# A four-stage hybrid of attention layers on one core: an order string for each engine, shared last score pieces, and first loads in smaller groups

### Which function is being tuned?

```python
qkv = x @ qkv_w + qkv_b
attn = jnp.einsum('bqc,bkc->bqk', q * scale, k)
attn = attn + rel_h[..., :, None] + rel_w[..., None, :]     # layers 0 and 1
attn = jax.nn.softmax(attn, axis=-1)
out = jnp.einsum('bqk,bkc->bqc', attn, v)
x = shortcut + (out @ proj_w + proj_b)
...
h = jax.nn.gelu(xn2 @ fc1_w + fc1_b, approximate=False)
x = x + (h @ fc2_w + fc2_b)
```

### What was edited?

Each of the three engines gets a class of strings of its own, and all strings are written anew; a run's pieces are the same on the three, in another order against the side chains, and only TensorE's strings have fillers. Layers 3 and 4 take the second scores of their last two units in one score piece: 8 pieces per run in place of 9. The fillers (W) played by TensorE over the kernel go from 148 to 124: 107 to 77 in loop a, 41 to 47 in loop b. At the start, TensorE, VectorE and ScalarE wait for the identity, the norm's columns and the row masks only; the rows of the first image are loaded apart from those after, the weights of layer 0 go through ScalarE's queue, and a one-element exponential is run early on ScalarE. Waits for the other loads move to their first use.

```diff
-    def __init__(self, name, scale, rel=0, pad=False, causal=False, merge=False):
+    def __init__(self, name, scale, rel=0, pad=False, causal=False, merge=False, late=False):
...
+        if late:
+            seconds = [[]] * lag + [[k] for k in range(n - 2)] + [[n - 2, n - 1]]
...
-L3 = Attn("l3", D ** -0.5)
-L4 = Attn("l4", HD ** -0.5)
+L3 = Attn("l3", D ** -0.5, late=True)
+L4 = Attn("l4", HD ** -0.5, late=True)
...
-START_A = "SnSnSnTnSnSnSnTSnSVSnSTSnSVSnV"
-WITH_A1_L0 = "SScWcScTcScWWScScTccScSVcScScWTWcWcSccSVScccVccc"
-WITH_A1_L1 = "ScScTWSccSTWcWScVTcccScccScVcWcVWcccccccc"
-WITH_A2 = "ScSTcWSccTSWcWSVcTSccScVcV"
-WITH_A3_L2 = "ScScTWSccTSWcnVScWTcWnSWcnSVnnnnVnnWnn"
-WITH_A3_L0 = "SccScSWTcSWWnWcSWncScTcnSnSnSnSVSTnnSnSVnnV"
-PLAIN = "SnSnWTSnWSWTSWSVTSWSVSWV"
-WITH_B1_NEXT = "nSncSncTSncnWnScWTScSVTcSncSVScnVcnWcc"
-WITH_B1_HIDDEN = "nScnhSchTSchWhScWTScSVTcSncWSVScnVcnWcc"
-WITH_B2_HIDDEN = "SchShTShcWhScTScSVTScSVScV"
-WITH_B2_NEXT = "ScnSnTSncWnScTScSVTScSVScV"
...
-TILE_ORDER = "ccPcMcMcMcMcMcM" + "rM" * 7 + "M" * (TILES - 15) + "nnMM"
...
+class TensorOrder:
+
+    START_A = "SnnSSWnWWTnnSSnSnSnTSSSnSnVTSWSVVn"
+    WITH_A1_L0 = "SScWcSTccSWSccScSTcccScVScScTWccWScSVSccccVccc"
+    WITH_A1_L1 = "ScScTWScTcSWSccVTSccWccccScVccWVcccccccc"
+    WITH_A2_L1 = "ScScTScTcScSVcTScVSccVc"
+    WITH_A2_L2 = "ScScTWScTSWcSccVcScTcSVVc"
+    WITH_A3_L2 = "ScWSWcTWSccScTWVScnWnTcSWnSVnnnnVcnnnn"
+    WITH_A3_L0 = "SccScccWSTSWScSnncWTcnSnSnSnSVSTnnnSnSVnV"
+    PLAIN = "SnSWWSnWTWSWWnWTSWWWSVSTSWVV"
+    WITH_B1_NEXT = "SncScnnSTcnnWnScWTScScVTScSVcVncWWcncn"
+    WITH_B1_HIDDEN = "ScnnhcShSTchWhSWTcScScTVSWWcSVcVnWcncnc"
+    WITH_B2_HIDDEN = "ShcShShTchScTScSVSTcScVV"
+    WITH_B2_NEXT = "SncSnTScnScTSccSVnSTcSVV"
+    TILE_ORDER = "PcMccMccrcMcMMrMMMMMrrMcMMMMrMrMMMMMMrMMMMMMMMMMMMMMMMMnn"
+
+
+class VectorOrder:
+
+    START_A = "nSSnSnTnnSSnSnTSSnVnSnnVSVSSTS"
+    WITH_A1_L0 = "SSccSTccScScScTcScccSScSVccTccScSVSccccVcc"
+    WITH_A1_L1 = "ScScTSccTScSTcScccScccccVcccccccccVV"
+    WITH_A2_L1 = "ScSTcSccTSccSTSVccVVcSc"
+    WITH_A2_L2 = "ScSTccSVcSTcccSVcVSTcSc"
+    WITH_A3_L2 = "ScSTScccVTScSSVVnTccnnnnnnnSnnnc"
+    WITH_A3_L0 = "ScccSSTcScncSnSccnSTnSSnVSnSSSTnnnnVnV"
+    PLAIN = "SSSTSSTSSnSTnnVVV"
+    WITH_B1_NEXT = "nSccnnSnSTncScnTSVcScnnSTcVccncVSc"
+    WITH_B1_HIDDEN = "hnncSShTcScSTcShcVVhSVScTcncSnnccc"
+    WITH_B2_HIDDEN = "ScShSVhhTcchSTcSSVTccVSS"
+    WITH_B2_NEXT = "ScSccSTcnnSnVcVSTSTVnSSc"
+    TILE_ORDER = "PcMcccMccMcMrMMMcMMrrMrrMMrMMMrMMMMMMMMMMMMMMMMMMMMMMnMnM"
+
+
+class ScalarOrder:
...
+    START_A = "SnnSSTnnTSSnSnSnSTSSnSnVVnSSnV"
+    WITH_A1_L0 = "ccSScccSSSTcTScSccScccVccSScScSTcScVcccVcc"
+    WITH_A1_L1 = "cSTScSccScScTVTScccccccSccVVcccccccc"
+    WITH_A2_L1 = "SccScSccTSTVSccSVSTccVc"
+    WITH_A2_L2 = "SccccScSSScTSVccTTSVcVc"
+    WITH_A3_L2 = "cSVcSVccnTSSScTTcncSnnnSnVnnncnn"
+    WITH_A3_L0 = "cSSnSTcncccSScTTVSccnSnSSnnSSnnnnSSnVV"
+    PLAIN = "SnnSSTSSVSTVTnSSV"
+    WITH_B1_NEXT = "ScTSncSncnnnSTcScScVnScTVScVcncncn"
+    WITH_B1_HIDDEN = "STnchhnccShhTSSTcVSccVcSScSncnncVc"
+    WITH_B2_HIDDEN = "cSShhhcSThScVcSScTSScTVV"
+    WITH_B2_NEXT = "ncnSTcnSnSTcVccSScSTSSVV"
+    TILE_ORDER = "PMcMcrccccMMcMcrMrMMMrMrMMMMMMrrMMMMMMMMMMMMMMMMMMMMMnnMM"
...
-    run(q, L0, 1, WITH_A1_L0, c=a1(q, 0))
-    run(q, L1, 0, WITH_A1_L1, c=a1(q, 1))
-    run(q, L1, 1, WITH_A2, c=a2(q, 0))
-    run(q, L2, 0, WITH_A2, c=a2(q, 1))
-    run(q, L2, 1, WITH_A3_L2, c=a3(q, 0), n=first(q, 0) if more else None)
+    run(q, L0, 1, plans.WITH_A1_L0, c=a1(q, 0))
+    run(q, L1, 0, plans.WITH_A1_L1, c=a1(q, 1))
+    run(q, L1, 1, plans.WITH_A2_L1, c=a2(q, 0))
+    run(q, L2, 0, plans.WITH_A2_L2, c=a2(q, 1))
+    run(q, L2, 1, plans.WITH_A3_L2, c=a3(q, 0), n=first(q, 0) if more else None)
...
-        loads_qkv = even([(ident[:, :], a["ident"]), (cols[:, :, :], a["cols"]), (one16[:, :], a["one16"]), (keyed[:, :], a["keyed"]), (halves[:, :], a["halves"]), (wts["l0"], a["lw0"])])
+        loads_first = even([(ident[:, :], a["ident"]), (cols[:, :, :], a["cols"]), (halves[:, :], a["halves"])])
+        loads_qkv = even([(wts["l0"], a["lw0"])])
+        loads_keys = [(one16[:, :], a["one16"]), (keyed[:, :], a["keyed"])]
...
-            sp.dma_start(xall[:, 0:TT, :], tokens[:, 0:TT, :]).then_inc(ld_x, 16)
-            for dst, src in loads_qkv:
+            sp.dma_start(xall[:, 0:2, :], tokens[:, 0:2, :]).then_inc(ld_x, 16)
+            for dst, src in loads_first:
+                sp.dma_start(dst, src).then_inc(ld_first, 16)
+            for dst, src in loads_keys:
                 sp.dma_start(dst, src).then_inc(ld_qkv, 16)
+            sp.dma_start(xall[:, 2:TT, :], tokens[:, 2:TT, :]).then_inc(ld_x1, 16)
...
-            pe.wait_ge(ld_qkv, 16 * len(loads_qkv))
+            pe.wait_ge(ld_first, 16 * len(loads_first))
...
-            act.wait_ge(ld_qkv, 16 * len(loads_qkv))
+            for dst, src in loads_qkv:
+                act.dma_start(dst, src).then_inc(ld_qkv, 16)
             act.wait_ge(set_up, 1)
+            act.activation(ge[:, 0, 0:1], gl[:, 0, 0:1], ACT.Exp).then_inc(warmed, 1)
+            act.wait_ge(warmed, 1)
+            act.wait_ge(ld_first, 16 * len(loads_first))
```

More of the change, by code:

```diff
@@ L217, in play, with start_a @@
             next(sides[piece], None)
-def start_a(q, run, jobs):
+def start_a(plans, q, run, jobs):
     first, a1, a2, a3 = jobs
@@ L224, in start_a, with round_a, start_b @@
         pass
-    run(q, L0, 0, START_A, n=first(q, 1))
-def round_a(q, run, jobs, more):
+    run(q, L0, 0, plans.START_A, n=first(q, 1))
+def round_a(plans, q, run, jobs, more):
     first, a1, a2, a3 = jobs
-    run(q, L0, 1, WITH_A1_L0, c=a1(q, 0))
-    run(q, L1, 0, WITH_A1_L1, c=a1(q, 1))
-    run(q, L1, 1, WITH_A2, c=a2(q, 0))
-    run(q, L2, 0, WITH_A2, c=a2(q, 1))
-    run(q, L2, 1, WITH_A3_L2, c=a3(q, 0), n=first(q, 0) if more else None)
+    run(q, L0, 1, plans.WITH_A1_L0, c=a1(q, 0))
[3 more added lines that the diff above has]
+    run(q, L2, 1, plans.WITH_A3_L2, c=a3(q, 0), n=first(q, 0) if more else None)
     if more:
-        run(q, L0, 0, WITH_A3_L0, c=a3(q, 1), n=first(q, 1))
-def start_b(q, run, jobs, ahead=None):
+        run(q, L0, 0, plans.WITH_A3_L0, c=a3(q, 1), n=first(q, 1))
+def start_b(plans, q, run, jobs, ahead=None):
     first, hidden, b1, b2 = jobs
@@ L247, in start_b @@
         next(started[1], None)
-    run(q, L3, 0, PLAIN, n=started[1])
+    run(q, L3, 0, plans.PLAIN, n=started[1])
 def tiles(plan, begin, tile, **sides):
@@ L262, in tiles, with round_b @@
     assert k == TILES
-def round_b(q, run, jobs, more):
+def round_b(plans, q, run, jobs, more):
     first, hidden, b1, b2 = jobs
     ahead = [first(q, im) if more else None for im in range(IMGS)]
-    run(q, L3, 1, WITH_B1_NEXT, c=b1(q, 0), n=ahead[0])
-    run(q, L4, 0, WITH_B1_HIDDEN, c=b1(q, 1), n=ahead[1], h=hidden(q, 0))
-    run(q, L4, 1, WITH_B2_HIDDEN, c=b2(q, 0), h=hidden(q, 1))
+    run(q, L3, 1, plans.WITH_B1_NEXT, c=b1(q, 0), n=ahead[0])
+    run(q, L4, 0, plans.WITH_B1_HIDDEN, c=b1(q, 1), n=ahead[1], h=hidden(q, 0))
+    run(q, L4, 1, plans.WITH_B2_HIDDEN, c=b2(q, 0), h=hidden(q, 1))
     if more:
-        run(q, L3, 0, WITH_B2_NEXT, c=b2(q, 1), n=ahead[1])
+        run(q, L3, 0, plans.WITH_B2_NEXT, c=b2(q, 1), n=ahead[1])
     else:
@@ L439, in program @@
         ps = ctx.enter_context(nc.psum_tensor("ps", [128, 8, 512], F32))
-        ld_x, ld_x_rest, ld_qkv, ld_rel, ld_rest, ld_b, ld_moe, ld_late, ld_ffn = (
-            sem(n) for n in ("ld_x", "ld_x_rest", "ld_qkv", "ld_rel", "ld_rest", "ld_b", "ld_moe", "ld_late",
+        ld_x, ld_x1, ld_first, ld_x_rest, ld_qkv, ld_rel, ld_rest, ld_b, ld_moe, ld_late, ld_ffn = (
+            sem(n) for n in ("ld_x", "ld_x1", "ld_first", "ld_x_rest", "ld_qkv", "ld_rel", "ld_rest", "ld_b", "ld_moe", "ld_late",
                           "ld_ffn"))
-        biased, set_up, const_ready, set_b, ffn2_summed, rows_known = sem("biased"), sem("set_up"), sem("const_ready"), sem("set_b"), sem("ffn2_summed"), sem("rows_known")
+        warmed, biased, set_up, const_ready, set_b, ffn2_summed, rows_known = sem("warmed"), sem("biased"), sem("set_up"), sem("const_ready"), sem("set_b"), sem("ffn2_summed"), sem("rows_known")
         stored = sem("stored")
@@ L540, in _ @@
         def _(pe):
+            plans = TensorOrder
             def mm(o, w, m, start=True, stop=True):
@@ L802, in first_a @@
                 pe.wait_ge(*q.next("n_xt1"))
+                if q.starting and not im:
+                    pe.wait_ge(ld_qkv, 16 * (len(loads_qkv) + len(loads_keys)))
                 yield from qkv_a(q, L0, im)
@@ L1062, in _ @@
             q = Port(sa)
-            start_a(q, run, jobs)
+            start_a(plans, q, run, jobs)
             pe.wait_ge(ld_rest, 16 * len(loads_rest))
@@ L1066, in _ @@
                 q.stage(t, t + 1)
-                round_a(q, run, jobs, True)
+                round_a(plans, q, run, jobs, True)
             q.stage(TURNS - 1)
```

(31 more changed lines are left out.)

### What does the profiler show before the change?

One profiled execution on the slowest core, in us unless ns is written; L12 is line 12 of the kernel. 1 busy time (PEld: TensorE's weight loads), 2 busy tenths in 40 slices (PEclk: granted clock), 3 DMA queues, 4 the chain that ended last, 5 costly groups with the idle time before them and its releaser, 6 DMA issues.

```text
span 1661.7 us, 36718 instructions
## 1 busy us (share of the span) xinstructions
PE 1526.3 (92%) x16006; PEld 1164.4 (70%) x16006; DVE 769.5 (46%) x1918; ACT 531.2 (32%) x820; POOL 152.9 (9%) x189
## 2 busy tenths in 40 slices
PE   6899999899999899999999999998899999999898
PEld 4577767677677677676777689975666666666566
DVE  4243445434445344364444533126644654554553
ACT  1223233233332232323333331123442343343342
POOL 1000000000000000010022101040110120000000
PEclk9899999999999999999999999999998999899999
DMA  9500000000000000000000447640000000000000
GB/s 305 226 1 2 2 1 2 2 2 1 1 2 2 2 2 2 1 2 2 2 21 25 139 127 219 181 129 1 1 20 10 2 20 11 1 1 1 11 1 10
DMA packets 28706, 61.92 MB, mean 37 GB/s; under 512 B 4473, under 2 KB 20828, under 8 KB 26915
## 3 DMA queue, kind: packets, MB, share of 16 engines
q1 hardware_dynamic: 19860, 49.45, 9.4%
q0 software_dynamic: 3072, 6.30, 1.3%
q10 hardware_dynamic: 5616, 3.84, 0.7%
HBM read 37.74 MB, written 21.82 MB: 36 GB/s over the span
## 4 chain that ended last, share of the span: by engine, by line
PE 76%; DVE 15%; ACT 4%; issue 2%; DMA 1%; SPq 1%; POOL 1%; ACTq 0%; DVEq 0%; POOLq 0%
PE ps L542 65%; DVE neg L1672 7%; ACT ring L1164 2%; PE ps L659 2%; PE ps L717 2%; PE ps L772 1%; PE ps L614 1%; DVE neg L1670 1%; PE ps L602 1%; PE ps L573 1%; PE ps L987 1%; DVE neg L1669 1%; DVE qm L1685 1%; DVE att L1581 1%; DVE moms L1735 1%
## 5 line engine op out<-in xcount | busy, mean ns | idle before, releaser
L1164 ACT ACTIVATE ring<-ps 128x1024 f32<-128x1024 f32 (+1 forms) x240 | 232.9, 981 | 361.0 <-PE ps L542 301.7
L1672 DVE TENSOR_REDUCE neg<-ps 128x4 f32<-128x1024 f32 x192 | 234.8, 1224 | 225.1 <-PE ps L542 225.1
L542 PE MATMUL ps<-kz,qt 32*128 32x256 f32 x1152 | 160.3, 402 | 28.2 <-DVE neg L1672 12.9
L542 PE MATMUL ps<-qm,kz 32*128 32x256 f32 x1152 | 159.9, 403 | 2.0 <-ACT ring L1164 1.1
L542 PEld LDWEIGHTS ps<-kz,qt 32*128 32x128 f32 x1152 | 90.0, 185 | 66.4 <-DVE neg L1672 31.2
L542 PE MATMUL ps<-ident 128*128 128x256 f32 x392 | 124.4, 415 | 9.9 <-DMA lw<-in_lw 9.3
L1443 POOL TENSOR_TENSOR rstds<-ves,nhalf 128x2 f32<-128x2 f32 x56 | 39.5, 706 | 998.2 <-DVE ves L1742 998.2
L542 PE MATMUL ps<-rw,relt 32*128 32x256 f32 (+1 forms) x864 | 118.0, 373 | 0.7 <-ACT xt L1207 0.7
L542 PE MATMUL ps<-ring,v 128*32 128x256 f32 (+1 forms) x1536 | 102.1, 376 | 7.0 <-ACT ring L1164 7.0
L542 PEld LDWEIGHTS ps<-qm,kz 32*128 32x128 f32 x1152 | 88.9, 185 | 22.0 <-issue 11.2
L542 PE MATMUL ps<-xt,lw 97*128 97x256 f32 x416 | 100.9, 394 | 2.8 <-DVE xp L1783 1.4
(11 more groups left out here) (285 smaller groups left out, 2624.5 us busy)
## 6 DMA issues: line engine op xcount, KB each, us to landing
rw<-in_moe SPq DMA_DIRECT2D x39, 384.0 KB, 3.6
rows_by_expert<-late SPq DMA_DIRECT2D x8, 1536.0 KB, 21.3
rw<-rows_by_expert SPq DMA_DIRECT2D x39, 96.0 KB, 3.1
rows_by_expert<-zone ACTq DMA_DIRECT2D x39, 96.0 KB, 3.6
lw<-in_moe SPq DMA_DIRECT2D x1, 1920.0 KB, 8.1
out<-xall SPq DMA_DIRECT2D x4, 384.0 KB, 2.7
lw<-in_lw SPq DMA_DIRECT2D x2, 720.0 KB
fc<-in_fc SPq DMA_DIRECT2D x2, 576.0 KB
```

Of the source, the lines that this page charges most:

```text
L542: return pe.matmul(o, w, m, start=start, stop=stop)
L1164: act.activation(dst, src, ACT.Exp).then_inc(*q.adds("exp_done"))
L1672: ins = dve.tensor_reduce(at, ps[:, b:b + 2, :].rearrange("p j (f k) -> p j f k", f=2), AX.X, ALU.max, negate=True)
```

### What were the times without the change?

| what | value |
|---|---|
| time, median of 3 runs | 1676.34 us (1671.50 to 1676.39) |
| profiled execution, its own time | 1663.46 us |
| span of its profile | 1661.7 us |
| TensorE matmul busy | 1526.3 us, 92% |
| TensorE matmul idle, span less busy | 135.4 us |
| VectorE busy | 769.5 us, 46% |
| ScalarE busy | 531.2 us, 32% |
| TensorE clock granted, mean | 0.98 |

### What did the forecast say?

The prediction took TensorE, busy for 1526 of 1662 us, to bound the kernel. Score pieces, fillers, waits and start summed to 17 + 6 + 14 + 3 = 40 us, so 1676 - 40 = 1636 us, range 1605 to 1662 us.

### Did it help?

The kernel now needs 1.2% less time.

The kernel after takes 1655.9 us (median of 6 runs, 1642.0 to 1670.6; the 1670.6 is a slow run, at a clock of 0.964, and is left out of the ratio) and the kernel before 1673.9 us (median of 6). The ratio is 0.9878, 95% interval 0.984 to 0.9917: 1.2% faster, 20 us by the ratio. Forecast were 40 us and 1636 us; the time lies within the range, at half the gain.

What follows compares the result with a forecast made beforehand.

Steps and rivals of the forecast that it cites:

- Score pieces: Layers 3 and 4, 16 runs without merging: nine score pieces become eight, 1.06 us less each, 17 us in all.
- Fillers: Whole kernel: 24 fewer W pieces at 0.53 us each, at most 13 us, half counted: 6 us less.
- the slow case: VectorE's side work goes ahead of the maxima; 120 shifts each wait 0.9 us: 1744 us, clock lower; chance of slower 0.06.
- Waits: TensorE's 135 us idle: own strings move VectorE's and ScalarE's side work, saving a tenth, 14 us; the least certain term.
- Start: First matmul waits until 9.28 us for layer 0's weights; fewer loads in front and early table load save 3 us.

### Why was the prediction right in direction and twice too large?

The kernel after is 1.2% faster (ratio 0.9878); forecast were 40 us, 2.4%. The main cause of the gain is loop b, the attention of layers 3 and 4, where the second scores of the last two units share a piece and each engine plays its own order: 538.1 us before, 513.7 after, 24.4 us less, of which 18 are left when each length is multiplied by its mean clock (517 and 498 us, an estimate of the time at full clock). With the shared piece taken out of the kernel after it took 1691.9 us in place of 1655.9; with a common order in loop b it took 1677.0. The main cause of the missing half is loop a, layers 0 to 2: the kernel after with the old strings of loop a took 1638.3 us, 18 us less (11 by the ratios to before), so the new strings there cost that much, and most of it is TensorE's clock.

- **Score pieces, forecast 17 us.** TensorE's part of the mechanism was right: two units' second scores take 1.08 us together, about as one unit's did (1.06). But the sum took TensorE's time as the kernel's, and that step failed with the old strings. Put alone into the kernel before, the shared piece gained 6 us by the ratio (1663.2 against 1672.4 us by medians): TensorE's busy time in loop b fell by 11.8 us and its idle time rose by 12.0. Within the new strings its removal cost 36 us, since 12.7 us of waits for the exponentials (25.6 in place of 12.9 us in loop b) and some clock (0.95 in place of 0.97) came with it. Prices for each part alone do not add up. In length times clock loop b took 517 us before, 511 with the shared piece alone, 504 when all three engines also played TensorE's new order (with its fillers), and 498 with an order for each.
- **Fillers, forecast 6 us.** The prediction counted half of 0.53 us for each of 24 fillers gone. This step failed, in its sign. 34 fillers taken out of loop a of the kernel before, and nothing else, made it 16 us slower (1688.1 us). At full clock a stretch with five fillers fewer was 132.5 us long, as before (132.4): at the place read, the wait behind two of them took over their time, 1.31 us in place of 0.25. The delay of 0.53 us seen in the timeline was the delay of one matmul, not of the wait behind it. And the mean clock fell from 0.972 (median of the runs of before) to 0.966, which I had as a remark in the slow case and not in the sum. In loop a of the trace all of the additional half clock fell in the attention of layer 0's second image, which lost two fillers in each turn and took 57.2 to 62.7 us in the four turns in place of 52.9 to 55.8.
- **Waits, forecast 14 us from all stages.** This step failed in loop a, where the new orders did the opposite: a stretch at full clock took 187.6 us with the new strings and 185.4 with the old. TensorE's idle time over the whole kernel rose from 135.4 to 152.4 us where 14 less were forecast. In loop b the own orders did pay, as the 21 us show that the common order cost; some 20 of the 27.8 us in the trace are the clock's, which fell to 0.93 where the gaps grew. The slow case took 0.9 us as the longest wait of a shift; another row of the trace before has one of 1.5 us.
- **Start, forecast 3 us.** TensorE's first matmul came 1.5 us sooner (7.79 against 9.28 us), and the point 80 us into the kernel 10.1 us sooner, about half of it by a clock of 0.96 in place of 0.91. Here four fillers were added. How much is the loads', the fillers' and the new order's was not tried.
- **The clock, not in the sum.** In the profiled run of after, one stretch ran at a clock of 0.70 and took 63.1 us, which in the turn before took 46.2 at 1.00. It began behind two gaps of about 0.7 us for VectorE, close together, where the old string had side work and more fillers. In three traces with the new strings of loop a the clock fell at this place in 4 of 9 turns, in three with the old strings in none of 9; loop a with the tiles took 1051.3 to 1064.9 us with the new and 1028.7 to 1036.2 with the old. With 34 fillers put back at other places the clock came back in part, but those fillers delayed TensorE (135.1 against 133.6 us for the same stretch), and the time was 1659.0 us, no gain.

Left open: whether the order or the 30 fillers fewer in loop a cost the clock, as no run has the old order's fillers at their places in the new order; how the gain of loop b divides between VectorE's own order and ScalarE's; and what a re-laid set of nine-piece strings would take.

### What carries over to other kernels?

A filler matmul can cost nothing where a wait stands behind it: 34 taken out of the old order of loop a returned nothing at full clock and cost 16 us by the clock. At other places it costs its time: 34 put into the new order cost about 12 us (an estimate, span times clock). Before counting one, compare when the wait behind it ends, not when the next matmul starts. A price of TensorE's busy time is a gain only if the chain through the other engines is shorter too: see whether a stretch gets shorter, at the same clock, and not whether its busy time falls. When a change is a bundle, keep its parts by stage: here the new start and loop b with the old strings of loop a gave 1638.3 us, 18 us better than the whole bundle.

### What did the runs show of the hardware?

The two levels of TensorE's clock, 1.00 and 0.50 of full speed (2.4 and 1.2 GHz), set much of the spread between runs of one kernel: in five runs of the kernel after, a mean clock from 0.972 to 0.984 went with 1660.7 to 1642.0 us, and the product of span and clock stayed within 1611 to 1614 us. I had not expected that gaps as short as 0.7 us, two of them within 4 us at a busy time of 2.59 of 4.00 us, could be followed by half clock, nor that it would stay there for some 37 us with TensorE busy for nearly all of that time. The same strings in the turn before had 1.00 for that stretch, so the same work may or may not lose it. Two fillers fewer behind shifts of layer 0's second image lowered the clock in all four turns (0.89 to 0.94 in place of 1.00), with all other attention runs of loop a as long as before.
